# A two-layer graph network on one core: the one-hot of destinations with three operands, divides and row sums of the attention on ACT and POOL

## The chip, the cores and the metric

The kernel runs on one core of a Trainium2 chip. The metric is the device time of one execution in microseconds. The engines are PE (TensorE), DVE (VectorE), ACT (ScalarE), POOL (GpSimd) and SP (SyncE, which issues transfers here); PEld is PE's weight load. Times in the rows count from the start of the span, from the first instruction to the last.

## The reference, cut to what matters

3125 nodes with 128 features, 103125 edges sorted by destination. Two layers, each followed by a residual sum and a layer norm.

```python
# layer 0: filters from 20 edge features, weighted by edge, summed by destination
h = x @ W_in + b_in
Wij = (ssp(f_ij @ Wf1 + bf1) @ Wf2 + bf2) * rcut_ij[:, None]
agg = segment_sum(h[idx_j] * Wij, idx_i)
x = layernorm(x + ssp(agg @ Wo1 + bo1) @ Wo2 + bo2)
# layer 1: attention over the same edges
e = leaky_relu(h_att[src] @ a1 + h_att[dst] @ a2, 0.2)
exp_e = exp(e - max(e))
alpha = exp_e / (segment_sum(exp_e, dst)[dst] + 1e-9)
h_neigh = segment_sum((x @ W1_w + W1_b)[src] * alpha, dst)
y = leaky_relu(x + h_neigh + (x * h_neigh) @ W2_w + W2_b, 0.2)
x = layernorm(x + y)
```

## The kernel before

All engines run hand-written queues with semaphores; within an engine the order of the code is the order of the work. The program is a row of blocks, and all engines meet between two blocks.

*Preparation* loads the constants (`CONST_LOADS`, among them `b2`, one row) and sorts out where each edge goes. *Convolution* goes through the edges in 202 halves of 512. For half k, DVE makes a one-hot of the destinations within a window of 42 nodes (`onehots`, L1440), PE gathers `h` with it and forms the filters, ACT copies the gathered rows with the edge's weight (L1337), DVE forms `filt` (L1445) and the product `x_rows` (L1449), and POOL scatters the half's rows to tables in HBM with four indirect transfers of 128 rows (L1759). `x_rows` has four buffers: DVE's product of half k waits for the scatters of half k - 4 to land. In between, by a fixed plan per half, DVE also makes one-hots that count edges per pair of nodes (`count_group`, L956 and L961, 175 times) and one-hots for the sums by source (`back_ones`, L1477), all with two operands in SBUF.

*Node block*: output of layer 0, layer norm, the score parts `s2_b` (per destination, 3150 columns) and the last column of `msg_sb` (per source), and the maximum over all edges (25 instructions of L2085). *Attention*: 25 units (c, h), five groups c of 630 destinations by five blocks h of 640 sources. The matrix of edge counts `c_in` comes from HBM for each unit. Per unit, DVE makes `bend` for the next unit (five times L2239), ACT exponentiates (L2185), DVE multiplies by the counts (L2255) and PE sums numerators and denominators over the sources (L2305, 25 products in 50 records). `bend` of a unit waits for PE to be done with the unit three earlier. After a group, its results pass through `average` (DVE: denominators, reciprocal, five divides L2208), `turn` (PE: transposes into `ps_v`), `mix` (DVE: `prod` = neighbour sum times x, L2216, and `total` = neighbour sum plus x, L2218), `output` (PE: per block of 126 rows `prod` by `w2`, `total` by the identity, ones by `b2`, L2294 to L2296), `slope` (ACT, L2179) and `finish_rows` (DVE: maximum, residual, statistics, L2225 to L1838). Where these stand among the next group's units is written out by hand: `average` and `turn` after (c,1), `mix` and `output` after (c,2), `slope` after ACT's exponentials of (c,4), `finish_rows` after (c+1,0). After the last unit the same steps run without cover, and a layer norm over all rows ends the kernel.

## Time and profile before

| | us |
|---|---|
| median of 3 runs | 1670.45 (1668.5 to 1677.12) |
| the profiled execution: its time | 1673.16 |
| the profiled execution: its span | 1670.9 |
| convolution, first to last scatter | 92.3 to 1214.4 |
| attention and the tail | 1415 to 1671 |

Busy shares over the span: PE 74%, DVE 79%, ACT 54%, POOL 54%. A matmul's row counts PE as busy while it is in the pipeline. A row of the timeline gives start, length, engine, line, operation, operands with their shapes, and in brackets how long the engine sat idle before it and what released it; "issue" is a time in which it waited for nothing that the profile shows. POOL's scatter rows are the time in which POOL handles the instruction, not the transfer.

### The profile page before, as it was taken

Reading aid. Unit: us, or ns where it says so; the run is one execution under the profiler, and the core shown is the slowest. Engines: PE = TensorE matmul, PEld = TensorE weight load, DVE = VectorE, ACT = ScalarE, POOL = GpSimd, SP = SyncE. Lnnn points to the kernel's source line nnn. Section 1 sums busy time; section 2 is a strip of 40 time slices with the busy share of each in tenths; the row PEclk is TensorE's granted clock in tenths of the full one; section 3 lists DMA queues with packets and bytes.
Section 4 is the critical chain, followed back from the end, with each engine's and each line's share of the span. In section 5 each row is a group of like instructions: output and inputs, shape, how many; then the busy total and the mean of one; then the engine's idle time right before and its main releaser. Section 6 shows DMA issues by size and latency. Waiting matters only on the chain. (4 is left out here: it accounts for less than half of the span.)

```text
span 1670.9 us, 28003 instructions
## 1 busy us (share of the span) xinstructions
PE 1240.6 (74%) x9007; PEld 998.4 (60%) x9098; DVE 1326.7 (79%) x2370; ACT 909.6 (54%) x2148; POOL 900.4 (54%) x844
## 2 busy tenths in 40 slices
PE   4387766888796688796889888897755740688884
PEld 4154435567675477684677767776653630687783
DVE  8778756478886678896789889896743899999994
ACT  1075655587686767686677777785402100544430
POOL 3067777777777777787777777777701000000000
PEclk8588978999899989998999999999976655899996
DMA  5233422378775768856878788879547300765531
GB/s 183 66 90 89 116 80 79 93 190 246 204 200 174 197 188 239 234 164 192 244 213 213 191 238 230 215 210 262 154 129 195 89 0 30 255 215 170 183 117 39
DMA packets 246340, 276.36 MB, mean 165 GB/s; under 512 B 34978, under 2 KB 194113, under 8 KB 242854
## 3 DMA queue, kind: packets, MB, share of 16 engines
q1 hardware_dynamic: 196944, 183.66, 38.0%
q10 hardware_dynamic: 23382, 37.35, 10.3%
q0 software_dynamic: 25856, 53.42, 9.9%
q8 instruction: 78, 1.28, 0.3%
q14 instruction: 80, 0.66, 0.1%
HBM read 163.13 MB, written 111.20 MB: 164 GB/s over the span
## 5 line engine op out<-in xcount | busy, mean ns | idle before, releaser
L1759 POOL DMA_INDIRECT edge_rows<-x_rows,pos x808 | 874.2, 1082 | 321.0 <-issue 224.9
L1177 PEld LDWEIGHTS ps_d<-back_one,back 128*128 128x128 f32 x2070 | 271.0, 206 | 81.3 <-issue 47.9
L1177 PE MATMUL ps_d<-back_one,back 128*128 128x128 f32 x2070 | 276.7, 290 | 28.1 <-DVE back_one L1477 28.0
L1449 DVE TENSOR_TENSOR x_rows<-ps_wh,h_edge 128x512 f32<-128x512 f32 x202 | 138.7, 687 | 187.9 <-DMA edge_rows<-x_rows,pos 110.2
L1337 ACT ACTIVATE h_edge<-ps_wh,w_col 128x128 f32<-128x128 f32 x808 | 229.1, 366 | 107.7 <-PE ps_wh L1133 101.9
L1126 PE MATMUL ps_v<-f_t,wf 128*128 128x512 f32 x404 | 236.3, 670 | 12.7 <-DMA f_t<-in_f_t 12.7
L971 PE MATMUL ps_wh<-yard 128*128 128x150 bf16 x1575 | 144.3, 239 | 125.5 <-DVE yard L961 88.6
L1140 PE MATMUL ps_wh<-wf,filt 128*128 128x128 f32 x1616 | 236.1, 291 | 0.7 <-DVE filt L1445 0.7
L971 PEld LDWEIGHTS ps_wh<-yard 128*128 128x128 bf16 x1575 | 114.6, 102 | 173.2 <-DVE yard L961 121.7
L1140 PEld LDWEIGHTS ps_wh<-wf,filt 128*128 128x128 f32 x1616 | 207.3, 201 | 2.2 <-DVE filt L1445 2.2
L1477 DVE TENSOR_TENSOR back_one<-back_lo,iota_f 128x384 f32<-128x384 f32 (+6 forms) x309 | 186.4, 603 | 6.9
L2305 PE MATMUL ps_wh<-loan,wgt 128*126 128x129 f32 x1250 | 153.9, 287 | 45.0 <-DVE wgt L2255 45.0
L2305 PEld LDWEIGHTS ps_wh<-loan,wgt 128*126 128x126 f32 x1250 | 150.1, 200 | 48.1 <-DVE wgt L2255 47.4
L1445 DVE SCALAR_TENSOR_TENSOR filt<-ps_v,sp_log 128x512 f32<-128x512 f32 x202 | 138.1, 683 | 25.7 <-ACT sp_log L1332 25.7
L2185 ACT ACTIVATE wgt<-wgt,s_less 128x630 f32<-128x630 f32 x125 | 92.2, 813 | 108.8 <-DVE wgt L2239 108.8
L961 DVE TENSOR_TENSOR yard<-yard 128x1350 bf16<-128x1350 bf16 x175 | 149.9, 856 | 0.0
L1328 ACT ACTIVATE sp_abs<-ps_v 128x512 f32<-128x512 f32 x202 | 120.4, 596 | 35.5 <-issue 24.6
L956 DVE TENSOR_TENSOR yard<-yard 128x1152 bf16<-128x1152 bf16 x175 | 131.5, 752 | 0.0
L1332 ACT ACTIVATE sp_log<-sp_abs 128x512 f32<-128x512 f32 x202 | 127.3, 630 | 6.4
L1330 ACT ACTIVATE sp_abs<-sp_abs 128x512 f32<-128x512 f32 x202 | 127.3, 630 | 6.4
L1370 ACT ACTIVATE x_rows<-lo_f 128x4 f32<-128x4 f32 x202 | 44.3, 219 | 149.2 <-DMA edge_rows<-x_rows,pos 149.0
L1350 ACT ACTIVATE yard<-ps_wh 128x450 f32<-128x450 f32 x175 | 96.7, 552 | 31.7 <-PE ps_wh L971 29.9
(311 smaller groups left out, 1516.0 us busy)
## 6 DMA issues: line engine op xcount, KB each, us to landing
c_tab<-yard SPq DMA_DIRECT2D x25, 1575.0 KB
c_in<-c_tab SPq DMA_DIRECT2D x25, 1575.0 KB, 6.6
dst_bc<-dst ACTq DMA_DIRECT2D x99, 252.0 KB
back<-edge_rows SPq DMA_DIRECT2D x42, 516.0 KB
edge_rows<-x_rows,pos POOLq DMA_INDIRECT x808
back<-edge_rows SPq DMA_DIRECT2D x50, 258.0 KB
back<-edge_rows SPq DMA_DIRECT2D x55, 193.5 KB
m_tab<-yard SPq DMA_DIRECT2D x25, 393.8 KB
```

The costliest lines, as they stand in the source:

```text
L956: nc.vector.tensor_tensor(oh_lo[:, buf, :, :].rearrange("p g (n u) -> p g n u", u=2), lo2[:, at, :].unsqueeze(2).to_broadcast([P, GP, P // ...
L961: return nc.vector.tensor_tensor(oh_key[:, buf, :, :].rearrange("p g (n u) -> p g n u", u=2), key2[:, at, :].unsqueeze(2).to_broadcast([P, ...
L971: mm = nc.tensor.matmul(count_bank[:, b * KW:(b + 1) * KW], oh_lo[:, buf, b * KT + k, :], oh_key[:, buf, b * KT + k, :], start=k == 0, sto ...
L1126: return nc.tensor.matmul(ps_v[:, j, :], wf1[:], rows, start=True, stop=True)
L1140: mm = nc.tensor.matmul(ps_wh[:, j, 0, q * D:(q + 1) * D], filt[:, j, q * P:(q + 1) * P], wf2[:], start=False, stop=True, skip_group_check ...
L1177: mm = nc.tensor.matmul(acc(m, c), back[:, n % BR, k0 + t, 0:D], back_one[:, m % 2, o + t, :], start=t == 0, stop=t == k1 - k0 - 1, skip_g ...
L1337: copy = nc.scalar.activation(h_edge[:, j, q, :], ps_wh[:, bank, 1, q * D:(q + 1) * D], ACT.Copy, scale=w_col[:, t(q)])
L1445: return nc.vector.scalar_tensor_tensor(filt[:, j, :], ps_v[:, j, :], 0.0, sp_log[:, j, :], ALU.max, ALU.add)
L1449: return nc.vector.tensor_tensor(x_rows[:, r, :, 0:D], ps_wh[:, j, 0, :].rearrange("p (q d) -> p q d", d=D), h_edge[:, j, :, :], ALU.mult)
L1477: return nc.vector.tensor_tensor(out, lo.unsqueeze(2).to_broadcast([P, count, P]), iota_f[:].unsqueeze(1).to_broadcast([P, count, P]), ALU ...
L1759: return pool.indirect_dma_start(table[s], bass.IndirectOffsetOnAxis(places_here, 0), rows, None)
L2305: mm = nc.tensor.matmul(num(c, b, D + 1), wgt[:, n % 3, b, k, :], msg_sb[:, h * HG + k, 0:D + 1], start=h == 0 and k == 0 and b % 3 == 0, ...
```

## The change

1. The one-hot of L1440 becomes a `scalar_tensor_tensor`: the window's offset, so far a second scalar per partition, is now a tensor operand that is broadcast over the 512 columns.
2. `s2_slope` is made by ACT at the end of the node block, and `s1_back` ahead of a wait of DVE there.
3. In the attention ACT makes the five divides (`scaled`, from PSUM with `inv` as scale). POOL adds x and the bias to the result (`rowsum`, two adds). PE adds `rowsum` to the output by two wide products with the identity, in place of five products each for `total` and for the bias row. `b2` is therefore loaded to all partitions. `turn`, `mix`, `output`, `slope` and `finish_rows` stand one unit later.

```diff
@@ CONST_LOADS
-                (w2[:], a["L1_gnn_W2_w"]), (b2[:], row(a["L1_gnn_W2_b"])),
+                (w2[:], a["L1_gnn_W2_w"]), (b2_b[:], a["L1_gnn_W2_b"].partition_broadcast(P)),
@@ onehots
-                    onehot(j, i % 2, slice(i, i + 1), slice(0, 1)).then_inc(onehot_done, 1)
+                    nc.vector.scalar_tensor_tensor(onehot_t[:, j, :], dst_bc[0:3 * WN, i % 2, j * HALF:(j + 1) * HALF],
+                                                   base_p[0:3 * WN, i:i + 1],
+                                                   win_off[0:3 * WN, 0:1].to_broadcast([3 * WN, HALF]), ALU.subtract,
+                                                   ALU.is_equal).then_inc(onehot_done, 1)
@@ node block, ACT
+                act.wait_ge(s2_done, NC)
+                nc.scalar.activation(s2_slope[:], s2_b, ACT.Copy, scale=SLOPE)
@@ node block, DVE
                 link(nc.vector.tensor_reduce(cand_max[:], cand[:], AX, ALU.max))
+                nc.vector.tensor_scalar(s1_back[:], msg_sb[:, :, MR - 1], SLOPE - 1.0, None, ALU.mult)
                 dve.wait_ge(turned, 1)
...
                 nc.vector.tensor_scalar(s1_less[:], msg_sb[:, :, MR - 1], neg_gmax[:, 0:1], None, ALU.add)
-                nc.vector.tensor_scalar(s1_back[:], msg_sb[:, :, MR - 1], SLOPE - 1.0, None, ALU.mult)
@@ attention, ACT
+                def scaled(c):
+                    act.wait_ge(inv_done, c + 1)
+                    need(act, nt_mm, c)
+                    need(act, rowsum_sum, 2 * c - 1)
+                    for b in range(CB):
+                        ins = nc.scalar.activation(neigh[:, b, :], num(c, b, D), ACT.Copy, scale=inv[:, b:b + 1])
+                    ins.then_inc(neigh_done, 1)
...
-                    if c and h == 4:
-                        slope(c - 1)
+                    if c and h == 2:
+                        scaled(c - 1)
+                    if c >= 2 and h == 0:
+                        slope(c - 2)
+                scaled(NC - 1)
+                slope(NC - 2)
                 slope(NC - 1)
+            @block.gpsimd
+            def _(pool):
+                for c in range(NC):
+                    pool.wait_ge(neigh_done, c + 1)
+                    need(pool, y_mm, c)
+                    nc.gpsimd.tensor_tensor(rowsum[:, :, :], neigh[:, :, :], x1[0:Q, c * CB:(c + 1) * CB, :],
+                                            ALU.add).then_inc(rowsum_sum, 1)
+                    pool.wait_ge(rowsum_sum, 2 * c + 1)
+                    nc.gpsimd.tensor_tensor(rowsum[:, :, :], rowsum[:, :, :],
+                                            b2_b[0:Q, :].unsqueeze(1).to_broadcast([Q, CB, D]),
+                                            ALU.add).then_inc(rowsum_sum, 1)
@@ attention, DVE
                     nc.vector.reciprocal(inv[:], denom[:]).then_inc(inv_done, 1)
-                    for b in range(CB):
-                        ins = nc.vector.tensor_scalar(neigh[:, b, :], num(c, b, D), inv[:, b:b + 1], None, ALU.mult)
-                    ins.then_inc(neigh_done, 1)
...
                     nc.vector.tensor_tensor(prod[:].rearrange("p (b n) -> p b n", n=Q), slots(ps_v_flat, P, Q), x,
-                                            ALU.mult)
-                    nc.vector.tensor_tensor(total[:].rearrange("p (b n) -> p b n", n=Q), slots(ps_v_flat, P, Q), x,
-                                            ALU.add).then_inc(mix_done, 1)
+                                            ALU.mult).then_inc(mix_done, 1)
...
-                nc.vector.tensor_scalar(s2_slope[:], s2_b, SLOPE, None, ALU.mult).then_inc(sloped_s2, 1)
-                dve.wait_ge(sloped_s2, 1)
...
-                    if c and h == 2:
+                    if c and h == 3:
                         mix(c - 1)
-                    if c >= 2 and h == 0:
+                    if c >= 2 and h == 1:
                         finish_rows(c - 2)
@@ attention, PE
                 def output(c):
+                    need(pe, steep_done, c)
+                    pe.wait_ge(rowsum_sum, 2 * c + 2)
+                    flat = rowsum[:, :, :].rearrange("p b d -> p (b d)")
+                    for o, n in ((0, 512), (512, CB * D - 512)):
+                        nc.tensor.matmul(ps_d_flat[0:Q, o:o + n], ident[0:Q, 0:Q], flat[:, o:o + n], start=True, stop=False,
+                                         skip_group_check=True)
                     pe.wait_ge(mix_done, c + 1)
-                    need(pe, steep_done, c)
                     for b in range(CB):
-                        o = ps_d_flat[0:Q, b * P:(b + 1) * P]
-                        nc.tensor.matmul(o, prod[:, b * Q:(b + 1) * Q], w2[:], start=True, stop=False)
-                        nc.tensor.matmul(o, total[:, b * Q:(b + 1) * Q], ident[:], start=False, stop=False)
-                        mm = nc.tensor.matmul(o, ones_row[:, 0:Q], b2[:], start=False, stop=True)
+                        mm = nc.tensor.matmul(ps_d_flat[0:Q, b * P:(b + 1) * P], prod[:, b * Q:(b + 1) * Q], w2[:],
+                                              start=False, stop=True, skip_group_check=True)
...
-                    if c and h == 1:
+                    if c and h == 2:
                         turn(c - 1)
-                    if c and h == 2:
+                    if c and h == 3:
                         output(c - 1)
```

## Rows read from the trace of the kernel before

**Rows 1.** The page's costliest groups: busy, mean ns, idle before and releaser.

```profile
L1759 POOL DMA_INDIRECT edge_rows<-x_rows,pos x808 | 874.2, 1082 | 321.0 <-issue 224.9
```

**Rows 2.** View of line 1759: ns min/median/max, first and last start us.

```profile
L1759 POOL DMA_INDIRECT edge_rows<-x_rows,pos x808: 963/967/4153, 92.3 to 1213.4; - x162
```

**Rows 3.** Stretches: length, busy us of PE, PEld, DVE, ACT, POOL; clock, DMA.

```profile
900.00:1150.00 250.00, 216.96 (x1740) 179.31 (x1761) 224.38 (x472) 185.57 (x458) 196.24 (x177) 0.96 0.82 216
```

**Rows 4.** Timeline of POOL and of DVE near 331 us: start, length, instruction.

```profile
331.44 0.97 POOL L1759 DMA_INDIRECT edge_rows<-x_rows,pos  x1 [0.30 <-issue]
...
331.53 0.40 DVE L1440 TENSOR_SCALAR onehot_t<-dst_bc,base_p,win_off 126x512 bf16<-126x512 int16 x1
```

**Rows 5.** Timeline near 627 us, DVE and POOL.

```profile
626.52 0.75 DVE L956 TENSOR_TENSOR yard<-yard 128x1152 bf16<-128x1152 bf16 x1
626.67 1.44 POOL L1759 DMA_INDIRECT edge_rows<-x_rows,pos  x1 [0.30 <-issue]
...
627.96 0.41 DVE L1440 TENSOR_SCALAR onehot_t<-dst_bc,base_p,win_off 126x512 bf16<-126x512 int16 x1
...
628.28 0.68 DVE L1445 SCALAR_TENSOR_TENSOR filt<-ps_v,sp_log 128x512 f32<-128x512 f32 x1
628.42 0.97 POOL L1759 DMA_INDIRECT edge_rows<-x_rows,pos  x1 [0.30 <-ACT x_rows L1370]
```

**Rows 6.** Timeline of DVE and of POOL near 238 us.

```profile
237.78 1.08 DVE L1543 SCALAR_TENSOR_TENSOR yard<-yard 128x896 f32<-128x896 f32 x1
...
238.35 1.35 POOL L1759 DMA_INDIRECT edge_rows<-x_rows,pos  x1 [0.30 <-issue]
```

**Rows 7.** Groups by line and form (L2239: attention): busy us, mean ns, idle before.

```profile
L1440 DVE TENSOR_SCALAR onehot_t<-dst_bc,base_p,win_off 126x512 bf16<-126x512 int16 x202 | 83.9, 416 | 4.5 <-DMA dst_bc<-dst 4.2
L1477 DVE TENSOR_TENSOR back_one<-back_lo,iota_f 128x512 f32<-128x512 f32 x49 | 33.9, 693 | 1.3
L2239 DVE SCALAR_TENSOR_TENSOR wgt<-s_slope,s_back,loan 128x630 f32<-128x630 f32 x125 | 100.2, 866 | 2.0 <-PE ps_wh L2305 1.7
```

**Rows 8.** View of L1923; timeline of DVE in node block and attention.

```profile
L1923 POOL TENSOR_TENSOR room<-room,c_b x5: 1531/1535/2117, 1276.0 to 1282.5; 126x640 f32<-126x640 f32 x5
...
1283.53 0.57 DVE L1837 COPY ln_mean<-mv 126x5 f32<-126x5 f32 x1
...
1509.51 0.17 DVE L1837 COPY ln_mean<-mv 126x5 f32<-126x5 f32 x1
```

**Rows 9.** Groups by line and form: slope of the scores, ACT ahead of it, L1337.

```profile
L2246 DVE TENSOR_SCALAR s_slope<-loan 128x3150 f32<-128x3150 f32 x1 | 1.8, 1802 | 0.3 <-PEq L1843 0.3
...
L2185 ACT ACT_TABLE_LOAD x1 | 1.3, 1283 | 56.0 <-PEq L1843 56.0
...
L1337 ACT ACTIVATE h_edge<-ps_wh,w_col 128x128 f32<-128x128 f32 x808 | 229.1, 366 | 107.7 <-PE ps_wh L1133 101.9 <-issue 3.6 <-DVE onehot_t L1440 1.0
```

**Rows 10.** Timeline after unit (2,0), PE and DVE.

```profile
1517.07 8.35 PE L2305 MATMUL ps_wh<-loan,wgt 128*126 128x129 f32 x50 [4.95 <-DVE wgt L2255]
...
1517.42 1.38 DVE L2208 TENSOR_SCALAR neigh<-ps_wh,inv 126x128 f32<-126x128 f32 x5
...
1526.38 5.67 PE L2305 MATMUL ps_wh<-loan,wgt 128*126 128x129 f32 x50
1526.58 0.81 DVE L2216 TENSOR_TENSOR prod<-ps_v,room 128x630 f32<-128x630 f32 x1 [0.51 <-PE ps_v L2284]
1527.31 0.80 DVE L2218 TENSOR_TENSOR total<-ps_v,room 128x630 f32<-128x630 f32 x1
```

**Rows 11.** Stretches as in rows 3: the start of the 8.35 us, and the tail.

```profile
1517.00:1520.00 3.00, 2.93 (x13) 2.93 (x14) 2.93 (x11) 0.38 (x1) 0.00 (x0) 0.50 0.55 143
...
1643.00:1653.00 10.00, 9.40 (x30) 7.09 (x30) 0.44 (x1) 0.07 (x1) 0.00 (x0) 0.50 0.00 0
```

**Rows 12.** Timeline of the tail, PE, first block of the last output.

```profile
1643.49 0.79 PE L2294 MATMUL ps_d<-w,prod 128*126 128x128 f32 x2 [3.50 <-DVE total L2218]
1644.08 0.64 PE L2295 MATMUL ps_d<-ident,total 128*126 128x128 f32 x2
...
1645.36 0.79 PE L2294 MATMUL ps_d<-w,prod 128*126 128x128 f32 x2
```

More of the change, by code:

```diff
@@ L148, in build @@
         b1x = sb("b1x", [1, MR])
-        b2 = sb("b2", [1, D])
+        b2_b = sb("b2_b", [P, D])
         c2row = sb("c2row", [1, D])
@@ L1815, in build @@
         msg_sb = loan[:, QN:QN + NB * MR].rearrange("p (b m) -> p b m", m=MR)
+        s2_slope = sb("s2_slope", [P, QN])
         neg_gmax = sb("neg_gmax", [P, 1])
@@ L2113, in build @@
             c_in = tmp("c_in", [P, 3, CB, HG, Q])
-            s2_slope = tmp("s2_slope", [P, QN])
             wgt = tmp("wgt", [P, 3, CB, HG, Q])
@@ L2119, in build @@
             prod = tmp("prod", [P, CQ])
-            total = tmp("total", [P, CQ])
+            rowsum = tmp("rowsum", [Q, CB, D])
             sloped = tmp("sloped", [Q, CB, D])
@@ L2127, in build @@
             c_here = sems("c_here", 3)
-            sloped_s2 = sem("sloped_s2")
             z_done = sem("z_done")
@@ L2135, in build @@
             neigh_done = sem("neigh_done")
+            rowsum_sum = sem("rowsum_sum")
             nt_mm = sem("nt_mm")
@@ L2203, in average @@
                     dve.wait_ge(den_done, c + 1)
+                    need(dve, neigh_done, c)
                     nc.vector.reciprocal(inv[:], denom[:]).then_inc(inv_done, 1)
-                    dve.wait_ge(inv_done, c + 1)
-                    need(dve, nt_mm, c)
-                    for b in range(CB):
-                        ins = nc.vector.tensor_scalar(neigh[:, b, :], num(c, b, D), inv[:, b:b + 1], None, ALU.mult)
-                    ins.then_inc(neigh_done, 1)
                 def mix(c):
```

## The prediction

> **What bounds the kernel now.** I first read the page's slices: DVE is busy for 79% of the span, POOL for 54%, and POOL works in the convolution alone. A share over the whole span hides two different limits, so I read the stages one by one.
>
> *Convolution (92 to 1214 us).* The page's group of POOL's scatters has 808 of them, 874.2 us busy, 1082 ns on average [rows 1], while the view of that line gives a median of 967 ns and first and last starts of 92.3 and 1213.4 us [rows 2]. The pitch is (1213.4 - 92.3)/807 = 1.39 us. A scatter that nothing disturbs takes 0.97 us and the next one starts 0.30 us later [rows 4, 5], so 808 of them need 808 x 1.27 = 1026 us. The rest is 874.2 - 808 x 0.967 = 93 us by which scatters are stretched. The row of a scatter says "issue" before it: POOL runs back to back, and this stage lasts as long as POOL does. DVE is busy for 224.38 of 250 us even in its fullest stretch [rows 3] and is not the bound.
>
> What stretches a scatter can be seen in single rows. At 626.67 one starts while DVE runs L956 (until 627.27) and takes 1.44 us: it ends 0.84 us after L956 does [rows 5]. At 238.35 one starts inside L1543, which ends at 238.86, and takes 1.35 us: again 0.84 us after that end [rows 6]. L956, L961, L1477 and L1543 read two SBUF operands. Scatters that start beside L1445 or L1449, which read PSUM and one SBUF operand, take 0.97 us. So a scatter does something at its start that waits for a DVE instruction of the first kind; the delay is that instruction's end minus the scatter's start, minus 0.13 us.
>
> *Attention (1415 to 1637 us) and the tail.* DVE works without gaps there, except where `mix` waits for PE (0.51 us at 1526.58) [rows 10]. From 1637 us on, one step waits for the next.
>
> **The change part by part.**
>
> *One-hot of destinations (L1440, 202 times).* Removed: a `tensor_scalar` of 126x512 with int16 in and bf16 out, 0.416 us [rows 7], of which 0.32 us pass before the next instruction starts (627.96 to 628.28) [rows 5]. Added: a `scalar_tensor_tensor` with the broadcast `win_off` as a second SBUF tensor. No instruction of the trace has this form and width; L1477 with two SBUF operands and 512 elements takes 0.693 us, and L2239, with a pointer scalar too, 0.867 us for 630 elements [rows 7]. L1543 takes 1.08 us for 896 elements [rows 6], 1.0 ns more per element than L1477; L2239 less 118 elements at that rate gives 0.75 us. I take 0.74 us; ends 0.68 and 0.75. DVE gets 202 x 0.33 = 67 us more work. In the fullest stretch, with 45 halves, that is 224.4 + 15 = 239 of 250 us [rows 3], so POOL stays the bound.
>
> What counts is how long the new form holds scatters up. Now L1440 does almost nothing to them: the scatter at 331.44 had started 0.09 us before L1440 and took 0.97 us [rows 4], and in the whole stage only four scatters are stretched by one, by 0.4 us together. The reason is phase: a scatter stretched by L956 lets the next start 0.84 + 0.30 = 1.14 us after L956's end, and L961 and L1440 end 1.10 us after it. At 628.42 a scatter starts 0.05 us after L1440 ended [rows 5]. I count 57 of the 202 one-hots that end less than 0.1 us before the next scatter's start. An instruction that ends 0.33 us later covers that start and costs 0.33 - 0.05 - 0.13 = 0.15 us: 57 x 0.15 = 8.6 us. Another 24 scatters start inside the one-hot; some 17 of these start late enough in it to be held, and lose 0.3 us each: 5 us. Sum: **+14 us**. Lower bound: the four stretched scatters of now, +0.4 us, if the phases move out of the way. Upper bound: starts at any phase, (0.74 - 0.13)^2/2 = 0.19 us squared per one-hot over the pitch of 1.39 us, 0.13 us x 202 = +27 us. I take 14, since the order of the queue that makes the phase is unchanged.
>
> The Trainium skill (SBUF — State Buffer, section "SBUF: two separate sides") speaks against the change: the port pair that VectorE and GpSimd share is an exclusive lock, and a VectorE instruction with two SBUF inputs takes it against a GpSimd instruction that reads SBUF. By that rule the three-operand form stays a holder and only holds longer; the trace agrees, with 1.35 us at 238.35 for a `scalar_tensor_tensor` [rows 6]. The same section warns that a two-port mode keeps GpSimd from writing descriptors. By that, dropping the `tensor_scalar` would gain; this is the third rival below.
>
> *Slope of the scores and `s1_back`.* L2246, 1.80 us at the head of the attention [rows 9], goes to ACT ahead of the barrier; L2103 goes into a wait. **-1.8 us**. ACT had been idle for 56.0 us there [rows 9], which covers the copy; without that cover it would stand on the same path as before and the gain would be gone.
>
> *Inside the attention, per group of five blocks.* Removed from DVE: five divides (five in 1.38 us, 1.3 us of it before the next instruction) and `total`, as long as `prod` (0.73 us from start to start) [rows 10]: 2.0 us, four times in the loop, **-8.1 us**. ACT gets five instructions of about 0.37 us [rows 9], in a gap of its queue; the exponentials of the next unit are queued behind `inv_done`, but need DVE's next `bend` first, so nobody waits.
>
> Added, a wait: `turn` moves from unit (c,1) to (c,2) on PE, `average` stays at (c,1), `finish_rows` moves there from (c,0) and `mix` moves to (c,3). PE then idles even longer before the unit ahead of `turn` than the 4.95 us of now, after which its granted clock is 0.50, the 1.2 GHz level [rows 11], and 50 matmuls take 8.35 us, against 5.67 us for the unit that follows [rows 10]. Now `average` (until 1518.8, 1.7 us from PE's release at 1517.07) stands between that unit's release and `mix`, and `mix` still waits 0.51 us. Afterwards nothing stands there: the wait becomes 0.51 + 1.7 = 2.2 us, 1.7 us more, with DVE's next `bend` queued behind it. Three times 1.7, and probably once more at c = 1: **+7 us**. If the clock holds, 0.
>
> Added, POOL's two `rowsum` adds per group: a like add takes 1.53 us [rows 8]. They read and write SBUF while DVE runs `bend`, which has two SBUF operands. The hold works in both directions: at 1283.53 the copy L1837 took 0.57 us and not 0.17 us, and ended with POOL's add [rows 8]. Each add that meets `bend` costs DVE about 1.4 us. At c = 1 both do; at c = 2 to 4 the first add falls beside `bn_stats`, which has one operand. Five: **+7 us**; ends 0 and 8 x 1.5 = 12 us.
>
> *PE and tail.* One of the five blocks of the last output takes 1645.36 - 1643.49 = 1.87 us at the 1.2 GHz level [rows 11, 12]. From 1644.08 on these are the identity product of `total` and the bias row, which go: 5 x 1.28 = 6.4 us. The two wide products of `rowsum` have as many columns as the five identity products of 0.64 us each, which overlap a little: about 2.8 us. They can start when POOL is done, some 5.5 us after the reciprocal (divides 1.6, two adds 3.1, a hold by DVE's residual sum 0.8), while `prod` ends some 6.7 us after it, behind `slope` and `finish_rows`: they end 1.6 us after `prod`. The divide and slope that ACT makes one after the other cost DVE's queue 0.4 us. Sum **-4.4 us**; ends -2 and -7. The broadcast load of the bias stands among a dozen constants and is set at 0; if it were awaited, below 1 us.
>
> Sum of the attention: -1.8 - 8.1 + 7 + 7 - 4.4 = -0.3, ends about -18 and +9. With +14 from the convolution this is 1673.2 + 14 = 1687 us (rounded) against the profiled execution. Its time lies 2.7 us above the median of the three runs, so against the median I forecast **1684 us**.
>
> **Rivals.**
> 1. *The one-hot's phase moves clear of the scatters.* Then the convolution stays, the attention comes to nothing, 1670 us. For it: L1440 costs 0.4 us today. Against it: the 0.05 us of margin in 57 cases.
> 2. *The attention gains while the convolution loses.* If PE's clock holds and the adds fall beside one-operand work, -12 us there against +14: 1672 us. For it: the longer gap of the new order is not in the trace, and POOL's place among DVE's instructions isn't either. Against it: three gaps of 4.95 us all ended in a slow unit.
> 3. *The other side, faster: the old two-port form is what slows descriptor writing, and the new one frees it.* It decides if scatters that overlap an L1440 are slow; scatters held until its end at any phase would lose 0.416^2/2 over the pitch of 1.39 us, 0.062 us x 202 = 12.6 us, and with 4 us less in the attention this gives 1654 us. Against it: the scatter at 331.44 overlaps all of L1440 and takes 0.97 us [rows 4].
> 4. *DVE becomes the convolution's bound.* It decides from 11 us of further DVE time per 250 us on; at 21 us, the 850 us of full traffic grow by 34 us, to some 1705 us. Against it: 239 of 250 [rows 3].
>
> **How the numbers follow.** Forecast 0.50, rival 1 0.22, rival 2 0.13, rival 3 0.08, rival 4 0.07. A measurement of this kernel can tell about 0.5%, 8.4 us, from no change. Slower: forecast and rival 4, less the forecast's low edge, 0.55; same: rivals 1, 2 and that edge, 0.34; faster: rival 3 and the best of rival 2, 0.11. The range leaves out rivals 3 and 4: 1664 to 1700 us; the forecast's own is 1676 to 1699.
>
> **What would show it.** Right: L1440's line at 0.7 us or more; the scatters' mean up by 14/808 = 17 ns to about 1.10 us with an unchanged median; in the attention single instructions of L2239 at 2 us beside POOL's adds; waits of `prod` for `ps_v` of over 2 us; no L2295 or L2296 in the tail. Wrong: a mean of the scatters at or below 1.082 us (then rival 1 or 3), or a DVE that waits for neither PE nor POOL between 1415 and 1637 us (rival 2).

## The result, and the profile after

| | before | changed |
|---|---|---|
| median of 15 runs each, us | 1671.16 (1662.30 to 1677.92) | 1681.10 (1675.93 to 1705.18) |
| profiled execution: time, span, us | 1673.16, 1670.9 | 1677.42, 1675.6 |
| start to first scatter | 92.3 | 93.4 |
| first to last scatter (convolution) | 1122.1 | 1134.4 |
| last scatter to the first `bend` (before: to L2246) | 200.9 | 200.4 |
| attention loop, to the end of TensorE's last unit | 221.4 | 219.8 |
| tail | 34.2 | 27.7 |

The ratio is 1.0064, with a 95% interval of 1.0043 to 1.0085: slower, by about 10 us. A second measurement (below) gave 1.0036, 1.0019 to 1.0053. The stage rows say where: the convolution lost 12.3 us and what follows it won 8.6. One of the 15 changed executions, that of 1705.18 us, ran at a granted clock of 0.706 where the others had 0.861 to 0.874; the ratio leaves it out. The profiled execution of the changed kernel lies 3.7 us below its median, that of before 2.0 us above its own, so the spans differ by less than the medians.

The page's groups of the changed kernel for the scatters and the one-hot (busy us, mean ns, idle before), against [rows 1, 7]:

```profile
L1762 POOL DMA_INDIRECT edge_rows<-x_rows,pos x808 | 886.7, 1097 | 321.9 <-issue 232.9
L1461 DVE SCALAR_TENSOR_TENSOR onehot_t<-dst_bc,base_p,win_off 126x512 bf16<-126x512 int16 x202 | 150.3, 744 | 4.8 <-DMA dst_bc<-dst 4.5
```

The view of the scatters' line (min/median/max ns), against [rows 2], and the stretch of [rows 3]:

```profile
L1762 POOL DMA_INDIRECT edge_rows<-x_rows,pos x808: 964/972/4126, 93.4 to 1226.8; - x162
```

```profile
900.00:1150.00 250.00, 214.49 (x1749) 177.05 (x1771) 240.12 (x472) 187.28 (x460) 196.66 (x176) 0.98 0.81 219
```

The one-hot takes 0.744 us (predicted 0.74), DVE is busy for 240 of 250 us (239), a scatter takes 15 ns more on average (17), at a median that hardly moves. In every profile of this study but that of the halves (249.2) the time from first to last scatter is the sum of the 808 scatters plus 247.6 to 247.9 us: POOL sets this stage, and only longer scatters lengthen it.

Timeline of DVE and POOL in the changed kernel, the hold that was forecast from [rows 5]:

```profile
679.08 0.74 DVE L1461 SCALAR_TENSOR_TENSOR onehot_t<-dst_bc,base_p,win_off 126x512 bf16<-126x512 int16 x1
679.54 1.13 POOL L1762 DMA_INDIRECT edge_rows<-x_rows,pos  x1 [0.30 <-issue]
679.74 0.68 DVE L1445 SCALAR_TENSOR_TENSOR filt<-ps_v,sp_log 128x512 f32<-128x512 f32 x1
```

The one-hot ends at 679.82 and the scatter at 680.67, 0.85 us later, as after L956 and L1543 [rows 5, 6]. I count 77 scatters of this kind, 57 of them stretched by 0.1 to 0.2 us; together 15.7 us.

The attention: groups by form and the waits of DVE (us in total, times, longest), both from the first `bend` to the last multiply of the changed kernel, against [rows 7, 8, 10]:

```profile
L2262 DVE SCALAR_TENSOR_TENSOR wgt<-s_slope,s_back,loan 128x630 f32<-128x630 f32 x125 | 102.6, 885 | 0.4 <-PEq L1847 0.3
L1841 DVE COPY ln_mean<-mv 126x5 f32<-126x5 f32 x3 | 4.6, 1519 | 0.1
L2241 DVE TENSOR_TENSOR prod<-ps_v,room 128x630 f32<-128x630 f32 x4 | 3.3, 814 | 7.1 <-PE ps_v L2305 7.1
```

```profile
DVE prod L2241 <- PE ps_v L2305: 7.1, 4, 2.0
DVE wgt L2262 <- PEq L1847: 0.3, 1, 0.3
```

Its timeline at c = 1 and at c = 2, and in the tail:

```profile
1483.54 6.55 DVE L2262 SCALAR_TENSOR_TENSOR wgt<-s_slope,s_back,loan 128x630 f32<-128x630 f32 x5
1485.14 2.21 POOL L2216 TENSOR_TENSOR rowsum<-neigh,room 126x640 f32<-126x640 f32 x1 [186.36 <-ACT neigh L2192]
1487.42 1.99 POOL L2219 TENSOR_TENSOR rowsum<-rowsum,b_b 126x640 f32<-126x640 f32 x1
...
1528.22 1.54 POOL L2219 TENSOR_TENSOR rowsum<-rowsum,b_b 126x640 f32<-126x640 f32 x1
1528.26 1.53 DVE L1841 COPY ln_mean<-mv 126x5 f32<-126x5 f32 x1
...
1537.18 7.89 PE L2329 MATMUL ps_wh<-loan,wgt 128*126 128x129 f32 x50 [6.64 <-DVE wgt L2276]
...
1647.99 0.23 DVE L2230 TENSOR_SCALAR denom<-ps_wh 126x3 f32<-126x3 f32 x2 [9.03 <-PE ps_wh L2329]
...
1653.72 2.47 PE L2315 MATMUL ps_d<-rowsum,ident 126*126 126x512 f32 x4 [2.06 <-POOL rowsum L2219]
...
1653.95 0.80 DVE L2241 TENSOR_TENSOR prod<-ps_v,room 128x630 f32<-128x630 f32 x1
...
1655.99 2.06 PE L2319 MATMUL ps_d<-w,prod 128*126 128x128 f32 x10
1658.08 0.70 ACT L2184 ACTIVATE sloped<-ps_d 126x640 f32<-126x640 f32 x1 [7.61 <-PE ps_d L2319]
```

Five `bend` instructions beside both adds take 6.55 us where five alone take 4.01, and the copy that took 0.17 us [rows 8] ends with POOL's add after 1.53. The unit ahead of `turn` takes 7.89 us after 6.64 us in which TensorE was idle; its granted clock in the first 3 us is 0.50, the 1.2 GHz level, as in [rows 11]. In the tail the wide products start ahead of `prod` and outlast it: `prod` is done at 1654.75, and its own five products start at 1655.99, 1.24 us later, and take 2.06 us.

### The profile page after: what moved, and what is told of

It is laid out like the page before. It is cut to its first block and busy times, and to the rows that moved or that the text cites. A ratio compares the mean times of both kernels' runs of the same rounds, so it can differ in the third digit from the quotient of the medians.

```text
span 1675.6 us, 27855 instructions
## 1 busy us (share of the span) xinstructions
PE 1220.1 (73%) x8927; PEld 980.0 (58%) x9018; DVE 1383.2 (83%) x2339; ACT 919.8 (55%) x2174; POOL 929.9 (55%) x854
## 3 DMA queue, kind: packets, MB, share of 16 engines
q8 instruction: 77, 1.26, 0.3%
## 5 line engine op out<-in xcount | busy, mean ns | idle before, releaser
L1762 POOL DMA_INDIRECT edge_rows<-x_rows,pos x808 | 886.7, 1097 | 321.9 <-issue 232.9
L1177 PEld LDWEIGHTS ps_d<-back_one,back 128*128 128x128 f32 x2070 | 265.0, 202 | 80.8 <-issue 45.8
L1177 PE MATMUL ps_d<-back_one,back 128*128 128x128 f32 x2070 | 271.1, 287 | 30.1 <-DVE back_one L1480 30.1
L1337 ACT ACTIVATE h_edge<-ps_wh,w_col 128x128 f32<-128x128 f32 x808 | 229.8, 367 | 101.3 <-PE ps_wh L1133 96.2
L1449 DVE TENSOR_TENSOR x_rows<-ps_wh,h_edge 128x512 f32<-128x512 f32 x202 | 138.2, 684 | 149.0 <-DMA edge_rows<-x_rows,pos 97.4
L1140 PE MATMUL ps_wh<-wf,filt 128*128 128x128 f32 x1616 | 239.5, 294 | 1.5 <-DVE filt L1445 1.5
L1126 PE MATMUL ps_v<-f_t,wf 128*128 128x512 f32 x404 | 230.8, 656 | 12.8 <-DMA f_t<-in_f_t 12.8
L2216 POOL TENSOR_TENSOR rowsum<-neigh,room 126x640 f32<-126x640 f32 x5 | 8.4, 1676 | 337.4 <-ACT neigh L2192 337.4
L2329 PE MATMUL ps_wh<-loan,wgt 128*126 128x129 f32 x1250 | 153.5, 286 | 55.1 <-DVE wgt L2276 55.1
L1461 DVE SCALAR_TENSOR_TENSOR onehot_t<-dst_bc,base_p,win_off 126x512 bf16<-126x512 int16 x202 | 150.3, 744 | 4.8 <-DMA dst_bc<-dst 4.5
L1445 DVE SCALAR_TENSOR_TENSOR filt<-ps_v,sp_log 128x512 f32<-128x512 f32 x202 | 138.0, 683 | 16.1 <-ACT sp_log L1332 15.7
L961 DVE TENSOR_TENSOR yard<-yard 128x1350 bf16<-128x1350 bf16 x175 | 149.9, 857 | 0.0
L1328 ACT ACTIVATE sp_abs<-ps_v 128x512 f32<-128x512 f32 x202 | 120.5, 597 | 32.8 <-issue 14.8
L956 DVE TENSOR_TENSOR yard<-yard 128x1152 bf16<-128x1152 bf16 x175 | 131.6, 752 | 0.0
## 6 DMA issues: line engine op xcount, KB each, us to landing
m_tab<-yard SPq DMA_DIRECT2D x25, 393.8 KB, 12.3
```

Source lines behind the costliest of these rows:

```text
L961: return nc.vector.tensor_tensor(oh_key[:, buf, :, :].rearrange("p g (n u) -> p g n u", u=2), key2[:, at, :].unsqueeze(2).to_broadcast([P, ...
L1126: return nc.tensor.matmul(ps_v[:, j, :], wf1[:], rows, start=True, stop=True)
L1140: mm = nc.tensor.matmul(ps_wh[:, j, 0, q * D:(q + 1) * D], filt[:, j, q * P:(q + 1) * P], wf2[:], start=False, stop=True, skip_group_check ...
L1177: mm = nc.tensor.matmul(acc(m, c), back[:, n % BR, k0 + t, 0:D], back_one[:, m % 2, o + t, :], start=t == 0, stop=t == k1 - k0 - 1, skip_g ...
L1337: copy = nc.scalar.activation(h_edge[:, j, q, :], ps_wh[:, bank, 1, q * D:(q + 1) * D], ACT.Copy, scale=w_col[:, t(q)])
L1445: return nc.vector.scalar_tensor_tensor(filt[:, j, :], ps_v[:, j, :], 0.0, sp_log[:, j, :], ALU.max, ALU.add)
```

## The experiments

The theory with which I went to the chip: the one-hot costs some 13 us because it holds scatters, and the attention wins some 8 by itself. Rivals: the loss sits in the attention; VectorE's time counts and not the hold.

**One-hot alone.** Before, with:

```diff
-onehot(j, i % 2, slice(i, i + 1), slice(0, 1)).then_inc(onehot_done, 1)
+nc.vector.scalar_tensor_tensor(onehot_t[:, j, :], dst_bc[0:3 * WN, i % 2, j * HALF:(j + 1) * HALF],
+                               base_p[0:3 * WN, i:i + 1],
+                               win_off[0:3 * WN, 0:1].to_broadcast([3 * WN, HALF]), ALU.subtract,
+                               ALU.is_equal).then_inc(onehot_done, 1)
```

> The kernel before with the three-operand one-hot alone. Theory (the one-hot costs by holding POOL's scatters, the attention part gains about 8 us by itself): 12 to 14 us slower than before, about 1684 us where before is at 1671; mean of a scatter 1.095 to 1.10 us, 70 to 85 scatters that end 0.84 us behind a one-hot (4 before), first to last scatter near 1134 us (1122 before), and from the last scatter to the end the same as before, within 1 us. Rival A (the one-hot moves phases only, the loss sits in the attention): 1671, first to last scatter near 1122. Rival B (the predicted sum, +14 in the convolution and -0.3 behind it, is right in its terms): 1685, which is the same here and is told apart by the next run.

Measured: 1683.45 us where before has 1671.05; 1.0066 (1.0042 to 1.0090). Scatter mean 1.096 us, 70 scatters held by a one-hot (14.6 us), first to last scatter 1133.1 us. From the last scatter to the end it took 453.4 us, 3.1 less than in the profile of before: kernels with an unchanged attention spread over 453.4 to 456.5 there, so the 1 us that I allowed was too narrow. The convolution's loss is the one-hot's.

**The old one-hot in the changed kernel** (the diff above the other way round):

> The changed kernel with the one-hot of before; the attention part and the slope of the scores stay changed. Theory: about 8 us faster than before, 1663 where before is at 1671 (ratio about 0.995), first to last scatter near 1122 us with a scatter mean of 1.08, loop of the attention 1.5 us shorter and tail 6.6 us shorter than before. The predicted sum (-0.3 behind the convolution): 1671. Rival A (the loss sits in the attention): 1680.

Measured: 1660.43 us; 0.9935 (0.9913 to 0.9956), first to last scatter 1116.9 us. The rest of the change is a gain of the size that the theory gave, and not the -0.3 of the predicted sum. From the last scatter to the end it took 448.8 us (456.5 before), with a tail of 28.6 us and a loop of 220.5: 5.6 of these 7.7 us stand in the tail. The convolution of this profile is 5 us shorter than that of before, which lies within the spread of single profiles with the old one-hot (1115.1 to 1125.4 us).

**The two-operand one-hot in three pieces.** Before, with:

```diff
-onehot(j, i % 2, slice(i, i + 1), slice(0, 1)).then_inc(onehot_done, 1)
+for o, n in ((0, 172), (172, 170), (342, 170)):
+    ins = nc.vector.tensor_scalar(onehot_t[:, j, o:o + n],
+                                  dst_bc[0:3 * WN, i % 2, j * HALF + o:j * HALF + o + n],
+                                  base_p[0:3 * WN, i:i + 1], win_off[0:3 * WN, 0:1], ALU.subtract, ALU.is_equal)
+ins.then_inc(onehot_done, 1)
```

> The kernel before with its two-operand one-hot cut into three pieces of about 170 columns: about the VectorE time of the three-operand form (an estimate from 160 ns for 5 columns and 414 ns for 512 gives 3 x 0.24 = 0.73 us a one-hot against 0.74), but in the form that held 4 scatters before. Theory (it is the hold): within 4 us of before, first to last scatter under 1126 us, scatter mean at or under 1.085 us, under 12 scatters held by the one-hot. Rival (it is the 66 us of VectorE time, the hold is only where one sees it): 10 to 14 us slower, as with the three-operand form, with DVE busy near 239 of 250 us between 900 and 1150 in both cases.

Measured: 1687.59 us; 1.0085 (1.0062 to 1.0107). The theory of the hold fails here. Its page's group of the scatters, and the same stretch as before:

```profile
L1764 POOL DMA_INDIRECT edge_rows<-x_rows,pos x808 | 889.8, 1101 | 320.9 <-issue 233.6
```

```profile
900.00:1150.00 250.00, 211.99 (x1732) 175.36 (x1754) 238.74 (x553) 186.03 (x458) 196.37 (x177) 0.98 0.78 216
```

DVE is as busy as with the three-operand form, a one-hot holds three scatters by 0.2 us in all, and yet the scatters are 15.6 us longer. The stretch has grown under instructions that the edit doesn't touch: behind L961 from 43.3 to 53.2 us (109 and 106 scatters), behind the comparisons of `back_ones` from 27.8 to 30.8, behind L956 from 12.4 to 14.8. All three lie above the six profiles with the old one-hot (40.2 to 47.0, 23.4 to 27.8, and 9.3 to 12.6 us). So the longer one-hot lengthens scatters by another way than a hold of its own.

I then looked at what DVE waits for ahead of each product (L1449): by time mostly a free slot of `x_rows`, that is, a landed scatter. The page's group for it and the waits (us in total, times, longest), before and with the three pieces:

```profile
L1449 DVE TENSOR_TENSOR x_rows<-ps_wh,h_edge 128x512 f32<-128x512 f32 x202 | 138.7, 687 | 187.9 <-DMA edge_rows<-x_rows,pos 110.2
DVE x_rows L1449 <- DMA edge_rows<-x_rows,pos: 110.2, 46, 7.0
DVE x_rows L1449 <- ACT h_edge L1337: 56.2, 57, 7.3
```

```profile
L1449 DVE TENSOR_TENSOR x_rows<-ps_wh,h_edge 128x512 f32<-128x512 f32 x202 | 138.0, 683 | 148.9 <-DMA edge_rows<-x_rows,pos 105.5
DVE x_rows L1449 <- DMA edge_rows<-x_rows,pos: 105.5, 42, 7.2
DVE x_rows L1449 <- ACT h_edge L1337: 27.6, 22, 6.4
```

Counted in the trace: before, DVE runs into the product without a wait (under 0.05 us) in 84 of 200 steps, with the pieces in 126. In the profile of before a step without a wait stretches its scatters by 0.55 us, one with a wait of 0.3 to 1 us by 0.28, one with a longer wait by 0.48. The new theory: each wait starts DVE's next instructions at a set distance behind a scatter's end; a step that loses its wait drifts against POOL, and more of its two-operand work meets scatters.

Two things in the same traces speak against this reading. The waits that went are those for ACT's `h_edge` (57 to 22), not those for a landed scatter (46 to 42). And in the profile of before a step that waits for a landed scatter stretches its scatters by 0.52 us, about as much as a step without a wait (0.55), while a step that waits for `h_edge` stretches them by 0.25; but the steps without a wait also hold the most work with two SBUF operands (2.9 us a step, 2.5 and 1.6 in the other two kinds), which explains much of the difference without any drift. Three kernels test whether the loss goes with the number of steps without a wait; why it would is not shown by them.

**The three-operand one-hot in halves** (in the changed kernel):

```diff
+for o in (0, HALF // 2):
+    ins = nc.vector.scalar_tensor_tensor(
+        onehot_t[:, j, o:o + HALF // 2], dst_bc[0:3 * WN, i % 2, j * HALF + o:j * HALF + o + HALF // 2],
+        base_p[0:3 * WN, i:i + 1], win_off[0:3 * WN, 0:1].to_broadcast([3 * WN, HALF // 2]),
+        ALU.subtract, ALU.is_equal)
+ins.then_inc(onehot_done, 1)
```

> The changed kernel with its three-operand one-hot cut into two halves of 256 columns: VectorE needs about as long or a little longer for a one-hot (an estimate from 744 ns for 512 columns and 160 ns for the 3 to 5 columns of small instructions: 2 x 0.44 us), but one instruction holds a scatter for half the time. Theory of the hold: what the one-hot's own instructions stretch falls from 15.7 us to 4 to 8 us, and the kernel comes to 1671 to 1676 us where before is at 1671. Theory of the lost slack (after the run with thirds: VectorE's time counts, whichever instruction holds; fewer steps have VectorE waiting for a free slot of x_rows, and a scatter is stretched more in a step without that wait): 1680 to 1690 us as for the changed kernel, with 115 to 130 of 200 steps without a wait ahead of the product.

Measured: 1684.40 us; 1.0091 (1.0067 to 1.0114), 131 steps without a wait. The stretch by the one-hot itself did fall, to 7.0 us (36 scatters), as both theories say, but the kernel did not get faster than the changed one. Its profiled execution lies 13 us below its median, so the stretch in it is at its low end.

**16 columns of the one-hot** (in the kernel before; the other columns are set to zero once ahead of the convolution, so most edges are left out of the result):

```diff
-onehot(j, i % 2, slice(i, i + 1), slice(0, 1)).then_inc(onehot_done, 1)
+nc.vector.tensor_scalar(onehot_t[:, j, 0:16], dst_bc[0:3 * WN, i % 2, j * HALF:j * HALF + 16],
+                        base_p[0:3 * WN, i:i + 1], win_off[0:3 * WN, 0:1], ALU.subtract,
+                        ALU.is_equal).then_inc(onehot_done, 1)
```

> The kernel before with 16 of the 512 columns of each one-hot made (the rest stays zero, so the gathered rows are left out in most edges): some 0.17 us in place of 0.416 us, about 40 to 50 us less VectorE time in the convolution. Lost-slack theory: faster by 6 to 12 us, more steps with a wait ahead of the product (130 or more of 200; 116 before), scatter mean near 1.07 us. Theory of the hold: no change within 3 us, since the one-hot of before holds three or four scatters by 0.4 us together.

Measured: 1668.12 us where before has 1668.93; 0.9999 (0.9984 to 1.0014). Here the new theory's numbers missed (6 to 12 us faster, 130 steps with a wait), and the theory of the hold had forecast what came, no change. The rows show where the time went:

```profile
L1461 DVE TENSOR_SCALAR onehot_t<-dst_bc,base_p,win_off 126x16 bf16<-126x16 int16 x202 | 58.8, 291 | 5.0 <-DMA dst_bc<-dst 4.7
L1449 DVE TENSOR_TENSOR x_rows<-ps_wh,h_edge 128x512 f32<-128x512 f32 x202 | 138.8, 687 | 206.1 <-DMA edge_rows<-x_rows,pos 130.0
```

The one-hot lost 25 us (83.9 to 58.8) and not 40 to 50, and 18 us of that reappear as idle time ahead of the product. The steps without a wait stay at 82 against 84. So here VectorE's time went down by 25 us without a gain, and the number of steps without a wait stayed with the result.

**The two-operand one-hot in two pieces** (before; as the three pieces, with 256 columns each):

> The kernel before with its two-operand one-hot in two halves: about half the added VectorE time of the three pieces (some 30 to 40 us against 69). Lost-slack theory: half of their loss, 5 to 10 us slower than before, with some 100 of 200 steps without a wait ahead of the product. Theory of the hold: no change within 3 us.

Measured: 1674.79 us; 1.0034 (1.0014 to 1.0054), 107 steps without a wait, 0.3 us of stretch by the one-hot itself. Between before and the three pieces, as the new theory has it. VectorE's busy time lies between theirs too (table below), so this run does not tell the two apart; only the 16 columns do.

All kernels without sums by TensorE side by side. The second column is DVE's busy time between 900 and 1150 us, the third the idle time ahead of L1449, the fourth the steps without that wait, the fifth the stretch by one-hots themselves. The ratios of rows with the attention changed contain what that wins:

| one-hot | DVE, us | idle, us | no wait | own, us | ratio |
|---|---|---|---|---|---|
| 16 columns | 220.6 | 206.1 | 82 | 0 | 0.9999 |
| before | 224.4 | 187.9 | 84 | 0.4 | 1 |
| two pieces | 233.0 | 166.6 | 107 | 0.3 | 1.0034 |
| three pieces | 238.7 | 148.9 | 126 | 0.2 | 1.0085 |
| three operands, alone | 240.2 | 149.9 | 119 | 14.6 | 1.0066 |
| old, attention changed | 227.2 | 180.0 | 85 | 0.3 | 0.9935 |
| old, attention changed (second measurement) | 225.7 | 188.8 | 84 | 0.3 | 0.9944 |
| three operands, attention changed | 240.1 | 149.0 | 123 | 15.7 | 1.0064 |
| three operands, attention changed (second measurement) | 239.1 | 153.5 | 116 | 15.0 | 1.0036 |
| halves, attention changed | 247.5 | 126.9 | 131 | 7.0 | 1.0091 |

The hold is not nothing, though. I averaged each step's stretch over four profiles with the old one-hot (before, the old one-hot in the changed kernel, and the two first kernels with TensorE's sums, below) and compared step by step. In the steps that wait in both kernels the stretch grows by 6.2, 5.9 and 9.3 us with three operands (alone, changed, changed again), by 3.1 with halves and by -0.4 with three pieces; in the steps that lost their wait or had none it grows by 7.1, 9.6 and 10.2, by 4.3, and by 19.6. This does not separate two ways. Of the 19.6 us with three pieces some 10 stand in steps that lost their wait and 9 in steps that had none before either; with three operands alone it is 1 and 7.

Counted by the instruction behind which a scatter ends, the three profiles with three operands have on average 15 us behind one-hots, 35 behind L961, and 45 behind L956 and the comparisons of `back_ones` together; the six with the old one-hot have 0.4, 44 and 37. So the one-hot's own stretch is about as large as the whole growth, and the others change among themselves by about nothing in sum. One profile is a weak witness: scatters sum to 867.2 to 877.7 us in the profiles with the old one-hot.

What is shown is that the loss consists of longer scatters, and that it stays when the one-hot's own hold is taken out (three pieces). How added VectorE time lengthens scatters behind other instructions, and what share of the three-operand form's loss is its hold, stays open.

**Without POOL's adds** (old one-hot; TensorE sums):

```diff
-pe.wait_ge(rowsum_sum, 2 * c + 2)
...
+for b0, b1 in ((0, 4), (4, CB)):
+    o = ps_d_flat[0:Q, b0 * D:b1 * D]
+    nc.tensor.matmul(o, ident[0:Q, 0:Q], neigh[:, b0:b1, :].rearrange("p b d -> p (b d)"), start=True,
+                     stop=False, skip_group_check=True)
+    nc.tensor.matmul(o, ident[0:Q, 0:Q], x1[0:Q, c * CB + b0:c * CB + b1, :].rearrange("p b d -> p (b d)"),
+                     start=False, stop=False, skip_group_check=True)
+    for b in range(b0, b1):
+        nc.tensor.matmul(ps_d_flat[0:Q, b * D:(b + 1) * D], ones_row[:, 0:Q], b2_b[0:1, :], start=False,
+                         stop=False, skip_group_check=True)
```

> The changed kernel with the one-hot of before, and without POOL's two adds in the attention: TensorE adds the average, the rows and the bias by identity products (2 + 2 + 5 products a group in place of 2). Theory (POOL's adds hold small VectorE work about 1.4 to 2.5 us at two places a group, and the tail waits 2 us for them; the TensorE work is beside other work in the loop but not in the tail): loop 3 to 6 us shorter than with the adds, tail within 1.5 us of it, so 1658 to 1661 where the kernel of the old one-hot is at 1663. Rival (the holds stand where nothing waits for them): 1663 or later, loop within 1.5 us of that with the adds.

Measured: 1664.64 us; 0.9957 (0.9936 to 0.9977), so no gain over the adds (0.9935). The groups by form and waits, from the first `bend` to the last multiply:

```profile
L2247 DVE SCALAR_TENSOR_TENSOR wgt<-s_slope,s_back,loan 128x630 f32<-128x630 f32 x125 | 100.1, 867 | 3.2 <-PE ps_wh L2318 2.9 <-PEq L1844 0.3
L1838 DVE COPY ln_mean<-mv 126x5 f32<-126x5 f32 x3 | 0.5, 170 | 0.1
```

```profile
DVE prod L2226 <- PE ps_v L2290: 7.0, 3, 2.4
```

The holds are gone (102.7 to 100.1 and 4.5 to 0.5 us: 6.6 us), so they were POOL's. But `bend` now waits 2.9 us for TensorE, and the last unit ends 12 us behind the last multiply and not 9: the loop is 219.0 us against 220.5.

**Sums behind the transposes.** The same products one unit earlier, the bias as two wide products, and the last `prod` ahead of the last residual sum but one:

```diff
     mm.then_inc(nt_mm, 1)
-def output(c):
     need(pe, steep_done, c)
     for b0, b1 in ((0, 4), (4, CB)):
...
+        nc.tensor.matmul(o, ones_row[:, 0:Q], b2_b[0:1, :].unsqueeze(1).to_broadcast([1, b1 - b0, D]),
+                         start=False, stop=False, skip_group_check=True)
+def output(c):
     pe.wait_ge(mix_done, c + 1)
```

> The kernel of the old one-hot, without POOL's adds, with TensorE's sums of average, rows and bias put behind the transposes one unit earlier, the bias as two wide products, and the last product of VectorE ahead of the last residual sum but one. In the run without POOL's adds VectorE's loop was 4.4 us shorter but the last unit of TensorE began 3 us late behind 25 products. Theory: that loss goes, loop near 216 us (220.5 with the adds), tail near 26.5 us (28.6), so some 5 us faster than the kernel of the old one-hot, near 1656 us. Rival (the sums only move TensorE's lateness to an earlier unit, and prod waits longer for ps_v): 1660 or later, with waits of prod above 8 us in total.

Measured: 1660.26 us; 0.9946 (0.9928 to 0.9965): the rival. The timeline of PE:

```profile
1601.63 8.04 PE L2318 MATMUL ps_wh<-loan,wgt 128*126 128x129 f32 x50 [5.29 <-DVE wgt L2263]
1609.51 1.28 PE L2291 MATMUL ps_v<-ident,neigh 126*128 126x126 f32 x10
...
1614.53 5.77 PE L2318 MATMUL ps_wh<-loan,wgt 128*126 128x129 f32 x50
```

The unit behind PE's idle time takes 8.04 us and not 5.77, and with 5 us of sums behind it TensorE is late until the end; the last unit again ends 12 us behind the multiply.

**Mixed.** TensorE sums for groups 0 to 2, POOL for the last two, with the sum of rows and bias ahead of the divides:

```diff
+need(pool, y_mm, c)
+nc.gpsimd.tensor_tensor(rowsum[:, :, :], x1[0:Q, c * CB:(c + 1) * CB, :],
+                        b2_b[0:Q, :].unsqueeze(1).to_broadcast([Q, CB, D]), ALU.add).then_inc(rowsum_sum, 1)
+pool.wait_ge(rowsum_sum, 2 * n + 1)
+pool.wait_ge(neigh_done, c + 1)
+nc.gpsimd.tensor_tensor(rowsum[:, :, :], rowsum[:, :, :], neigh[:, :, :], ALU.add).then_inc(rowsum_sum, 1)
```

> As the run with the sums behind the transposes, but for the last two groups POOL makes the sums (rows plus bias ahead of the divides, then the average), two adds each in place of TensorE's products. In that run the slow unit of TensorE and 5 us of sums behind it left the last unit 12 us behind VectorE's last multiply (9.0 with POOL's adds), and in the tail the sums took 5.6 us. Theory: the last unit ends 9 us behind the last multiply again, POOL's adds of the one group inside the loop cost VectorE 2 to 4 us, the tail is 26 to 27 us (28.4): from the last scatter to the end 443 to 446 us (447.1 and 448.8 in the two kernels it comes from), so 1655 to 1659 us. Rival (each us taken from one engine comes back on the other): 446 us or more.

Measured: 1656.29 us where before has 1673.27; 0.9908 (0.9886 to 0.9930), the fastest of the study. From the last scatter to the end 440.4 us, loop 217.0, tail 25.9; in the tail:

```profile
1631.91 1.93 PE L2326 MATMUL ps_d<-rowsum,ident 126*126 126x512 f32 x4
1632.15 0.81 DVE L2239 TENSOR_TENSOR prod<-ps_v,room 128x630 f32<-128x630 f32 x1 [1.03 <-PE ps_v L2304]
...
1633.67 1.26 PE L2330 MATMUL ps_d<-w,prod 128*126 128x128 f32 x10
1634.97 0.70 ACT L2181 ACTIVATE sloped<-ps_d 126x640 f32<-126x640 f32 x1 [4.71 <-PE ps_d L2330]
```

The slope starts 7.2 us after TensorE's last unit (10.1 in the changed kernel, 16.3 before). Of the 2.9 us against the changed kernel 1.6 stand ahead of `prod`, which no longer stands behind the residual sum and its statistics, 0.5 between its start and its own products, and 0.8 in these (1.26 us at a granted clock of 1.00, against 2.06 at 0.60).

**Do the parts add up?** The changed kernel and the one with the old one-hot once more, side by side on one chip:

> The changed kernel once more, on the same chip and beside the same runs as the next one, so that the one-hot's price can be read from one call. If the parts add up (one-hot alone +11 to +12, attention alone -6 to -8 by the stage from the last scatter on), it is 4 to 6 us slower than before; if the one-hot costs more beside the changed attention, 9 to 11 us slower.

> The changed kernel with the one-hot of before, once more beside the changed kernel. If the parts add up, 6 to 8 us faster than before (ratio 0.995 to 0.996) and 11 to 13 us faster than the changed kernel; if not, 10 to 11 us faster than before and some 20 us faster than the changed kernel.

Measured: 1678.39 us, 1.0036 (1.0019 to 1.0053), and 1663.59 us, 0.9944 (0.9929 to 0.9959), against 1673.27: +5.1 and -9.7. Their difference is 14.8 us, against 12.4 for the one-hot alone and the 20 of the other case. Each interval is about 3 us wide to either side, so whether the parts add up is not decided: the 14.8 lies nearer to the 11 to 13 us of the case in which they do, the -9.7 nearer to the 10 to 11 of the other. The first pair (+10 and -11) had lain at the far ends.

## Why the prediction was right or wrong

- **Sign and time.** Forecast 1684 us and slower; measured 1681.1 and 1678.4. The direction holds; the size, 0.64% or 0.36%, lies to either side of the bound of 0.5%. That the time fits so well is partly luck: against the profiled execution the forecast was 1687 us, and the changed kernel's profiled execution took 1677.42. The sum of the attention was some 7 us too high, and the convolution's +14 is right in size, but the reason given for it is not the only one that gives this size. The ends of the attention's sum, stated as about -18 and +9, come to -16.9 and +7.1 from its terms.
- **One-hot: duration and holds.** 0.744 us for 0.74; 57 scatters stretched by 0.1 to 0.2 us for 57 at 0.15; 15.7 us for 14. This step held in its rows, though not as an account of the whole stage: behind L961 the same profile has 32.5 us and not 43.3, behind L956 and the comparisons 46.1 and not 40.2. The Trainium skill (SBUF — State Buffer, section "SBUF: two separate sides") says that an instruction of VectorE with two SBUF inputs, once started, holds off an instruction of GpSimd that reads SBUF until it ends; the trace agrees, 0.85 us from the one-hot's end to the scatter's at 680.67.
- **One-hot: the 67 us of VectorE time.** This step failed. I set that time at nothing because DVE had room in 239 of 250 us and POOL stayed the bound. POOL did stay the bound, but three pieces without a hold, with 69 us of VectorE time, cost 0.85% and made the scatters 15.6 us longer: the added time itself can lengthen scatters behind L961, L956 and the comparisons. By which way is open; that lost waits do it was argued and is not shown.
- **Attention: the sum of -0.3.** This is the mis-sized term. From the last scatter to the end five profiles with the old attention took 454.5 us on average (453.4 to 456.5) and five with the changed one 447.5 (445.3 to 448.8): -7.0. Loop, in the profiles of before and after: divides and `total` -8.7 (DVE is busy for 205.3 and 203.1 us between the first `bend` and the last multiply, the latter with 6.5 us of holds; predicted -8.1); POOL's holds +2.4 in `bend` and +4.1 in L1841, +6.5 (predicted +7, but all in `bend`); the wait of `prod` from 2.1 to 7.1, +5.0 (predicted +7); and 2.1 us of waits of `bend` and the multiply for TensorE and ACT that vanished, which the sum did not have since I read DVE as working without gaps there. With the slope's -1.8 that is -1.1; the rows give -1.6 (predicted +4.1).
- **Tail: -6.5 for -4.4**, -6.1 of it before the slope starts. The picture held: the wide products outlast `prod` by 1.44 us (predicted 1.6) and keep its own products waiting for 1.24, and `prod` starts 0.75 us later behind ACT's two steps (0.4). What was too small are the gains: the last output's products take 2.06 us and not 9.41, 7.35 less (6.4; I had left 2.95 us at the 1.2 GHz level, and the granted clock is 0.60 in that stretch), and the 0.8 us of `total` ahead of them were not in the sum.
- **Rivals.** The second (attention gains, convolution loses) has the signs of what happened, at -7 and not -12, but not its conditions: TensorE's clock did fall ahead of `turn` (7.89 us for a unit), and POOL's adds did hold DVE, by 6.5 us. The first fails: 77 scatters were held by a one-hot, for 4 before. The third fails: with 16 columns of the old form left the scatters were no shorter (872.6 us against 874.2). The fourth fails: at 240 of 250 us POOL's gaps still came to 247.6 us in total, as before.

## What to carry to other kernels

An engine that isn't the bound can still pay for more work: here 69 us more on VectorE, without a hold of its own, cost 14 to 17 us in a stage that GpSimd bounds, although VectorE was busy for no more than 238.7 of 250 us in its fullest stretch. A busy share doesn't show this. Where the steps that waited are counted, the loss went with the number that no longer wait, but why is open here, so the count is a hint and not a price. Taking time from such an engine is not the mirror image: 25 us less bought nothing. And before a sum of stage costs is trusted, each removed or added instruction should be laid on the timeline beside what runs then; the largest errors here were waits and a removed step that the sum had not listed, a clock that was not the one assumed, and a wait sized too long, some 1 to 2 us each.

## What the runs showed of the hardware

- A `tensor_scalar` from int16 to bf16 on 126 partitions took 291 ns for 16 columns, 347 for 256 and 416 for 512: mostly a fixed part. My estimates for pieces (0.17 us for 16 columns) were far too low by the records' durations; in DVE's busy time the convolution with three pieces still has only 69 us more (886.4 and 955.0 us), since successive instructions overlap.
- POOL's add of 126x640 took 1.54 us beside one-operand work and 2.0 to 2.2 us beside `bend` or, in the tail, the residual sum, and a copy of 126x5 begun beside it took 1.53 us in place of 0.17. The Trainium skill (SBUF — State Buffer, section "SBUF: two separate sides") says that of the two engines the one that starts first keeps the shared ports for its whole instruction; the copy that ends with the add agrees.
